# Wider empty products and modulation columns streamed 16 times at the start of an adaLN block

## The edit

`WARM[0]` goes from three empty products of 128 columns to two of 256, `WARM[1]` from two of 128 to one of 256, and `WARM[6]`, between the two halves' transposes, from none to one of 128. The modulation's products stream the 8 columns of `silu` 16 times over, so each writes 128 columns of its bank where it wrote 8, and VectorE reads the first copy. The load of the first third of `wmod` moves from SyncE's queue, where it was third, to ScalarE's, where it is second.

```diff
-WARM = (3, 2, 0, 1, 1, 1, 0, 5)
+WARM = (2, 1, 0, 1, 1, 1, 1, 5)
...
-            sp.dma_start(wm[:, 0:2 * D], wmod[:, 0:2 * D]).then_inc(wmod_a_in, 16)
             sp.dma_start(wm[:, 2 * D:], wmod[:, 2 * D:]).then_inc(wmod_in, 16)
...
             act.dma_start(c_sb[:], cond).then_inc(c_in, 16)
+            act.dma_start(wm[:, 0:2 * D], wmod[:, 0:2 * D]).then_inc(wmod_a_in, 16)
...
-            md = O[1][:, 0:4 * B].rearrange("p (m b) -> p b m", m=4)
+            md = O[1][:].rearrange("p (m r b) -> p b m r", m=4, b=B)[:, :, :, 0]
...
+            def keep_warm_wide(n):
+
+                wide = ident[:].rearrange("p (r c) -> p r c", r=1).to_broadcast([P, 2, P])
+                for _ in range(n):
+                    pe.matmul(C[:, 0:2 * P], ident[:], wide, start=True, stop=True)
+
...
             pe.wait_ge(pool_ident, 2)
-            keep_warm(WARM[0])
+            keep_warm_wide(WARM[0])
             pe.wait_ge(c_in, 16)
             pe.transpose(A[:, 0:B], c_sb[:], ident[0:B, 0:B]).then_inc(pe_cT, 1)
-            keep_warm(WARM[1])
+            keep_warm_wide(WARM[1])
             wm6 = wm[:].rearrange("p (m d) -> p m d", m=6)
 
             def modulation(n, ms):
+
+                columns = silu[:].rearrange("p (r b) -> p r b", r=1).to_broadcast([P, P // B, B])
                 for m in ms:
-                    mm = pe.matmul(O[1][:, n * B:(n + 1) * B], wm6[:, m], silu[:], start=True, stop=True)
+                    mm = pe.matmul(O[1][:, blk(n)], wm6[:, m], columns, start=True, stop=True)
                     n += 1
                 mm.then_inc(pe_mod, 1)
```

## The program it belongs to

```python
mod = (silu(c) @ wmod).reshape(8, 6, 1, -1)
sa, ca, ga, sb, cb, gb = (mod[:, n] for n in range(6))
ga, gb = (sign(g) * maximum(abs(g), 0.25) for g in (ga, gb))      # sign(0) = 1
h = layernorm(x) * (1 + ca) + sa
f = h @ W + b
a = softmax(f @ f.T + clip(|i - j|, 0, 10) * 0.01)
x = x + ga * (a @ f)
h = layernorm(x) * (1 + cb) + sb
hp = h shifted by one token along the sequence (zeros first)
xr, xk = mu_r * h + (1 - mu_r) * hp, mu_k * h + (1 - mu_k) * hp
out = x + gb * sigmoid(xr @ W_r.T) * (relu(xk @ W_k.T) ** 2 @ W_v.T)
```

## Baseline

| | before |
|---|---|
| median of 3 runs | 123.49 us (122.99 to 123.51) |
| the profiled execution | 122.54 us, span 120.7 us |
| TensorE matmul busy | 110.4 us (91% of the span) |
| VectorE busy | 89.4 us (74%) |
| ScalarE busy | 84.3 us (70%) |
| GpSimd busy | 57.1 us (47%) |
| matmul busy, 0 to 4 us | 2.49 us |
| matmul busy, 4 to 8 us | 3.42 us |
| granted clock, 0 to 24 us | 1.00 |

### Profiler output for the unedited kernel

The page is one execution under the profiler, slowest core; times in us unless marked ns, Lnnn a source line. Parts: engine busy times, 40 slices in busy tenths (PEclk is TensorE's granted clock), DMA queues, the critical chain, the costliest instruction groups (busy, mean ns, idle before and its releaser), DMA issues.

```text
span 120.7 us, 2276 instructions
## 1 busy us (share of the span) xinstructions
PE 110.4 (91%) x694; PEld 88.5 (73%) x694; DVE 89.4 (74%) x328; ACT 84.3 (70%) x167; POOL 57.1 (47%) x128
## 2 busy tenths in 40 slices
PE   4989989979999999999999999999999997898980
PEld 4746759866977696859786878778787976696860
DVE  4776964993599839991999299946993499678691
ACT  4356589357977699669956996689776847734860
POOL 5514077714265187608680677248644175045240
PEclk9999999999999999999999999999999999999997
DMA  3770299400000002000300030001100300002006
GB/s 93 194 191 1 41 301 309 98 0 0 0 0 3 0 8 87 0 3 0 92 0 0 0 87 0 0 5 47 40 3 0 87 5 3 0 0 87 0 0 174
DMA packets 9964, 5.91 MB, mean 49 GB/s; under 512 B 849, under 2 KB 9697, under 8 KB 9953
## 3 DMA queue, kind: packets, MB, share of 16 engines
q1 hardware_dynamic: 9936, 5.78, 17.3%
q10 hardware_dynamic: 16, 0.00, 0.0%
HBM read 3.68 MB, written 2.11 MB: 48 GB/s over the span
## 4 chain that ended last, share of the span: by engine, by line
DVE 41%; PE 24%; ACT 19%; issue 10%; DMA 2%; SPq 1%; DVEq 0%; ACTq 0%
DVE scores L580 15%; ACT u L401 9%; ACT pT L358 8%; DVE xs L629 7%; PE pv L793 6%; DVE st L476 5%; PE bank_c L657 4%; DVE xrT L517 4%; PE scores L771 3%; DMA wm<-in_L_wmod_dram 2%; DVE mx L580 2%; DVE mv L482 1%; PE pv L760 1%; DVE nmx L589 1%; DVE nmx L591 1%
## 5 line engine op out<-in xcount | busy, mean ns | idle before, releaser
L343 ACT ACTIVATE xn<-xs,sh,rstd 128x128 f32<-128x128 f32 x56 | 24.0, 506 | 10.7 <-POOL sh L265 10.7
L793 PE MATMUL pv<-ftok,pT 128*128 128x129 f32 x256 | 30.0, 275 | 0.1
L793 PEld LDWEIGHTS pv<-ftok,pT 128*128 128x128 f32 x256 | 29.3, 191 | 0.8 <-issue 0.8
L580 DVE CUSTOM_DVE_ANT_0 scores<-scores,bias 128x512 f32<-128x512 f32 x32 | 21.2, 721 | 0.6 <-PE scores L731 0.6
L358 ACT ACTIVATE pT<-scores 128x512 f32<-128x512 f32 x32 | 16.5, 603 | 6.3 <-PE scores L771 6.3
L263 POOL TENSOR_TENSOR rstd<-ve,neg_half 128x2 f32<-128x2 f32 (+1 forms) x21 | 16.9, 806 | 1.8
L260 POOL TENSOR_SCALAR ve<-mv 128x2 f32<-128x2 f32 (+1 forms) x21 | 4.1, 193 | 26.6 <-DVE mv L482 26.0
L514 DVE SCALAR_TENSOR_TENSOR xkT<-bank_c,now,u 128x512 f32<-128x512 f32 x6 | 4.5, 750 | 16.3 <-ACT u L401 16.3
L476 DVE BATCH_NORM_STATS2 st<-xs 128x6 f32<-128x128 f32 x64 | 14.8, 282 | 1.3 <-DMA xs<-in_L_attn_x_dram 0.6
L725 PE MATMUL scores<-fT_hi 128*128 128x512 f32 x32 | 15.2, 475 | 0.0
L331 POOL TENSOR_TENSOR fT_lo<-fT,fT_hi 128x512 fp32r<-128x512 f32 x7 | 8.9, 1274 | 8.0 <-ACT fT_hi L354 8.0
(11 more groups left out here) (118 smaller groups left out, 199.7 us busy)
## 6 DMA issues: line engine op xcount, KB each, us to landing
xs<-in_L_attn_x_dram SPq DMA_DIRECT2D x7, 256.0 KB, 6.0
out_dram<-ys SPq DMA_DIRECT2D x7, 256.0 KB, 2.3
gates<-gate_dram SPq DMA_DIRECT2D x1, 896.0 KB, 5.5
xs<-in_L_attn_x_dram SPq DMA_DIRECT2D x2, 128.0 KB, 2.2
wm<-in_L_wmod_dram SPq DMA_DIRECT2D x1, 256.0 KB, 3.1
out_dram<-ys SPq DMA_DIRECT2D x2, 128.0 KB, 2.2
wm<-in_L_wmod_dram SPq DMA_DIRECT2D x1, 128.0 KB, 2.9
wa<-in_L_attn_W_dram SPq DMA_DIRECT2D x1, 64.0 KB, 2.7
```

Of the source, the lines that this page charges most:

```text
L343: ins = act.activation(dst[:, j], xs[:, b, j], ACT.Identity, scale=rs[:, j:j + 1], bias=sh[:, j:j + 1])
L580: dve.tensor_tensor_reduce(E[i][:], E[i][:], bias[:, (NT - 1 - i) * P:(NT - 1 - i) * P + S], 1.0, LOWEST, ALU.add, ALU.max, mx[:, i:i + 1] ...
L793: mm = pe.matmul(O[h][:, j * (D + 1):(j + 1) * (D + 1)], pT[:, k, blk(2 * h + j)], ftok[:, k], start=(k == 0 and j == 0), stop=(k == NT - ...
```

## Forecast, written ahead of the run

The prediction took a chain of small dependent steps to bound the start, no engine full. A 0.8 us gain from earlier full speed less 0.15 us net costs gave about 0.65 us, so 122.85 us, range 122.2 to 123.6 us.

## Measured

The edit saved 1.0% of the run time.

The change takes 122.07 us (median of 4 executions, 121.89 to 122.20) against 123.40 us before (median of 4, one execution more than in the table above, 122.99 to 123.51): ratio 0.9897, 95% interval 0.9870 to 0.9924. The two profiled executions, though, are only 0.43 us apart: 122.54 us before, 122.11 us after. All times compared here are of fast executions; a single one of 123.88 us, of the kernel with only the streamed columns, counts as slow and is in no ratio.

A forecast was written before the change was run, and what follows sets the result against it.

The forecast's parts named there:

- half speed until about 10 us: Start of the kernel: TensorE was read as running at about half its later speed until roughly 10 us.
- full speed some 3 us earlier: Denser TensorE work before 7 us was to bring full speed some 3 us earlier, ahead of the projections.
- the gain from earlier full speed: At the products into bank_a and bank_c and the gate product: 0.8 us counted, before costs.
- the three products between 7 and 10 us: Products into bank_a and bank_c and gate product: about 0.56 us each, saving 0.3 to 0.4 each, 1.1 at most.
- 0.65: Net gain at the start, about 0.65 us, expected to carry through to the end.
- this wait and that for the second modulated half: Second projection waits for its modulated half, VectorE still makes low parts; so 0.8 us counted of 1.1 at most.
- The condition's transpose: Cost at the start: two wide products replacing three narrow ones hold this transpose back by about 0.2 us.
- the rstd behind it: Held back with the condition's transpose and VectorE's second statistics, by about 0.2 us; at work from 5.21 us before.
- The streamed modulation: Modulation's four records, 1.01 us with 8 columns, become like four of 128 columns at 1.22 us: 0.2 us more.
- a net loss of 0.15 us in the sum: Transpose delay and streamed modulation, 0.2 us each, set against wmod issued about 0.4 us earlier: 0.15 us lost net.

## Review

### Why the time fell by about twice what was forecast

**The main cause.** TensorE starts the kernel at half speed: products of 512 columns come 0.43 us apart at the lower level and 0.23 us apart at the full one, 1.2 and 2.4 GHz. The moment at which it reaches full speed differs from execution to execution. The denser work of the change (wider empty products at the start, one more between the two halves' transposes, modulation products that stream 128 columns instead of 8) brings it forward: to 7.86 us in the trace of the change, against 10.12 and 9.78 us in the two traces of the kernel before. These moments are where the stretches of granted clock that the traces hold begin, and the lengths of the matmuls agree in each trace. The three products behind the second transposes then took 1.88 us of the chain instead of 2.83, and the late executions are gone: all ten of the denser kernel took 121.79 to 122.20 us, where 27 of before took 122.27 to 123.59. The later full speed comes, the longer the kernel, in the profiled executions, but for the two whose moments lie 0.16 us apart (the one with only the load moved, 10.65 us and 122.97 us, is left out, as it also waits for x):

| kernel | full speed, by the lengths of its matmuls | by its first stretch of clock | time us | span us |
|---|---|---|---|---|
| the change with 8 modulation columns | before 5.6 us | 5.01 us | 121.91 | 120.1 |
| the change | 7.3 to 8.1 us | 7.86 us | 122.11 | 120.3 |
| the change with the load back on SyncE | 7.3 to 8.1 us | 8.02 us | 122.09 | 120.3 |
| before, second trace | 9.1 to 10.0 us | 9.78 us | 122.45 | 120.6 |
| before, first trace | 10.1 to 10.6 us | 10.12 us | 122.54 | 120.7 |
| before, with the modulation streamed | 10.2 to 10.9 us | 10.80 us | 122.82 | 121.0 |
| before, without its early empty products | 12.2 to 12.5 us | 12.27 us | 123.45 | 121.6 |

**The executions without a trace.** No execution of before over 123 us was traced, but the mean granted clock of each is known. It lies under 1.00 where the clock falls to half before the end, when TensorE has no work left (from 119.0 us in the second trace of before). In the five traces of kernels without the whole of the denser work it rises with the moment of full speed: 0.993 at 9.78 us, 0.994 at 10.12, 0.995 at 10.65, 0.996 at 10.80 and 0.999 at 12.27; in the three others, with full speed at 5.01 to 8.02 us, it is 1.000. Of 27 executions of before, the ten with 0.993 to 0.996 took 122.38 to 122.78 us, the seven with 0.997 to 0.999 took 122.97 to 123.23, and seven of the ten with 1.000 took 123.24 to 123.59. The other three with 1.000 took 122.27 to 122.45; they may be executions with early full speed, which is not shown. So, read by this figure, the long executions of before are those in which full speed came late. In the six executions of the denser kernel with the load on SyncE it also lies between 0.995 and 1.000, so the moment probably still differs there, but the times stay within 0.4 us.

**Right: the speed and not the load.** The forecast read half speed until about 10 us from lengths, against a printed clock of 1.00, and expected full speed some 3 us earlier, ahead of the projections. It came 2.3 us earlier (7.86 us against 10.12), during the first of them. With only the load of `wmod` moved the kernel took 123.16 us against 122.97 for before beside it (ratio 1.0022, interval 0.9994 to 1.0050). With the denser work and the load left on SyncE it took 121.94 us (0.9918, interval 0.9890 to 0.9945). The move is worth nothing that can be measured. In the trace of the kernel with only the load moved, the move takes the wait for `wmod` out of the chain and puts the wait for the second half of x in its place, and the second transposes come at 7.02 us instead of 6.61.

**Wrong: the step that failed.** The term of the sum that was too small is the gain from earlier full speed, 0.8 us before costs. It counts the three products between 7 and 10 us (two projections and the gate product), since it was worked out from one trace of before, in which full speed came at about 10 us, and that was taken for the kernel. The traced execution was a lucky one: 122.54 us, where the four timed ones lay between 122.99 and 123.51. Of the 1.33 us, the two traced executions show 0.43; nearly all the rest is the 0.86 us from the traced execution of before to the median of the timed ones. In most executions of before full speed came later than in the trace, by the mean clocks above, so that the first scores were slow as well. The price of that is seen in the kernel without early empty products: with full speed at 12.27 us it took 123.45 us, 1.34 us more than the profiled execution of the change and 0.91 us more than that of before. The first five products of the scores there cost 0.73, 0.43, 0.43, 0.43 and 0.33 us of the chain, 2.35 us in all; in the first trace of before the first took 0.45 and each later one 0.23 to 0.25, about 1.4 us in all. The difference of about 0.95 us is close to the 0.91 us of the time. What the change removes is mostly this spread, 1.3 us in the 27 later executions of before and 0.4 us in the ten of the denser kernel, with the load on either queue. Some of the 1.33 us is chance: the four executions of before that it rests on had a median of 123.40 us, the 27 later ones 122.97, and beside those the denser kernel with the load on SyncE gained 1.03 us.

**Between the two traces the gain was smaller than reckoned.** It is 0.43 us, not 0.65. The three products took 0.68, 0.67 and 0.53 us of the chain, where 0.56 each was reckoned: TensorE was still slow for a part of the first, and they saved 0.95 us where the forecast allowed up to 1.1. They started 0.17 us later, so the last of them ended at 9.35 us instead of 10.12, 0.77 us sooner. But the first scores also need VectorE's low part, made from ScalarE's high part: TensorE waited 0.33 us for it and had the first three products of the scores done at 10.65 us instead of 11.06. So 0.36 of the 0.77 us are given back at once. The forecast named this wait and that for the second modulated half, and allowed 0.3 us for both.

**The costs were about right in sum, not one by one.** The condition's transpose came 0.43 us later (3.52 against 3.09 us) where 0.2 was reckoned; most of that was hidden, and the rstd behind it started 0.17 us later. The streamed modulation took 0.07 us more than before (1.06 against 0.99 us), and 0.20 us more with the load back on SyncE (1.19 us), where 0.2 us more was reckoned. The second transposes came 0.17 us later, against a net loss of 0.15 us in the sum.

**Both parts of the denser work are needed.** With the change but the modulation back at 8 columns the time spread from 121.85 to 123.33 us; with the streamed columns as the only change to before, from 121.68 to 123.23 us, and one execution took 123.88. Each has some executions as short as the change (2 of 10 and 3 of 10) and others as long as before. Only both together put all ten executions at the short end. Which of the two kinds of empty product the streamed columns need, the wide ones or the one between the transposes, was not tried.

**A moment that is not the program's.** With the modulation at 8 columns and all else of the change, two transposes at 5.64 us took 0.44 us in an execution of 121.91 us, against 0.67 after the change at 5.58 us, and other executions of the same kernel took up to 123.33 us. The kernels without the whole of the denser work spread by 1.0 to 1.6 us, the denser kernel by 0.4. The Trainium skill, "TensorE: Matmul & The Clock Gate", section "Part 1: The HAM clock gate (the "warmup" mystery)", says that the clock is gated to half when TensorE is cold, and that the window over which its activity is watched is free-running and does not restart with the kernel, so that one kernel shows different numbers of cold matmuls; the trace agrees with the half speed (0.43 against 0.23 us) and the times with the spread. The same section puts the price of the ramp under 1% of a typical span. Here the executions of one kernel alone differ by 1.2% (121.85 to 123.33 us with 8 columns), and if all of that is the moment of full speed, the ramp costs more than the Trainium skill says; the measurement decides.

### What to carry to other kernels

Before a start-up change is priced, set the profiled execution's time against the timed ones: here it was 122.54 us against a median of 123.49, and most of the gain that the trace could not show lay in that gap. Set the mean granted clock of each execution beside its time as well: here the two rose together in 24 of 27 executions. Read TensorE's speed at the start from the lengths of known matmuls, in pairs of equal shape early and late. To make a start like this one dependable, fill TensorE from its first possible instruction until the projections; half of the filling gave only more lucky executions, and the median hardly moved (122.78 against 122.97 us and 122.70 against 123.05).

### What the hardware showed that was not expected

- The granted clock read 1.00 from 8 to 12 us in an execution in which products of 512 columns came 0.43 us apart until 12.2 us, about twice the later distance of 0.23. The stretches of clock in that trace begin at 12.27 us: where none was recorded the figure is 1.00, and it can't be used for the start of this kernel.
- One program with the same inputs differs by up to 1.6 us from execution to execution on a single core (121.68 to 123.23 us with the streamed columns alone), without the one of 123.88 us.
- The five empty products that the kernel before had at its start gave it nothing measurable (ratio without them 1.0006, interval 0.9974 to 1.0038), while denser ones gave about 1 us.
- With the first third of `wmod` on ScalarE's queue, the second half of x, ahead of it on SyncE's, landed 2.8, 3.1 and 3.3 us after its issue in three traces, against 2.1 to 2.6 us in five with the load behind it on SyncE's. At 3.3 us VectorE sat idle for 0.57 us, until 4.53 us; in the trace of the change, at 2.8 us, nothing waited for it.
